# A perceiver kernel on eight cores: setup and the first batch split in two parts by heads, with half of the first part's query placements issued from ScalarE

## The chip, the cores and the metric

The kernel runs on the eight cores of one Trainium2 chip, each with 4 of the 32 batches; the cores exchange nothing. The metric is the device time in microseconds of the slowest core. The engines are TensorE (PE, matmuls into the eight PSUM banks), VectorE (DVE), ScalarE (ACT), GpSimd (POOL) and SyncE (SP, which issues transfers).

## What is computed

Two layers act on x (32 x 64 x 256) with a context of 32 x 1601 x 64. The change lies in the first operation, a cross attention with 16 heads and rotary keys:

```python
q_hk = (hidden_q @ Wq.T).reshape(b, s, H, K)
q_big = jnp.einsum('bshk,hkq->bshq', q_hk, w_kc_q)
kv_rope = kv_c * cos[None] + _rotate_half(kv_c) * sin[None]
q_r = jnp.einsum('bshq,hqr->bhsr', q_big, W_qr)
k_r = jnp.einsum('bld,hdr->bhlr', kv_rope, W_kr)
scores = jnp.einsum('bhsr,bhlr->bhsl', q_r, k_r)
attn = jax.nn.softmax(scores, axis=-1)
ctx_c = jnp.einsum('bhsl,bld->bhsd', attn, kv_rope)
ctx_lat = jnp.einsum('bhsd,hkd->bshk', ctx_c, w_kc_kv)
out = ctx_lat.reshape(b, s, H * K) @ Wo.T
```

Behind it stand a self attention, a sparse feed-forward block, a second cross attention, a second self attention and a mixture of experts, each added to x.

## The kernel before

**Setup** joins weights first, so that a query is one product of the normalised x and the joined weight, and a key is the rotated context itself. For the 16 heads, as 8 pairs (a head of the lower and one of the upper half): `join_qr(n)` multiplies w_qr and w_kc (n = 0, 1, each over 4 pairs), `join_kr` multiplies by w_kr for all, `query_job(n)` by wq (n = 0 to 3, two pairs each), `turn_to_query(n)` turns the result, `queries(n, i)` makes the queries of two pairs for all four batches. ScalarE copies them from PSUM as a float16 high part (`query_copy`), VectorE makes the low part (`query_lows`). `out_job(n)` joins the output weights, `join_weights(0)` and `join_row(0)` those of the self attention behind. The keys of a batch are rotated (`rope_products` on VectorE, `rope_sum`), split in high and low (`key_highs`, `key_lows`), turned on TensorE (`turn_keys`) and copied (`copy_keys`).

Queries have to change partitions before scores can use them: SyncE waits for all four `query_high`, issues four transfers q_both<-q_hi (L630), waits for all `query_low` and issues two more, q_shift<-lows (L634). All scores of all batches wait for the six (`query_placed`).

**Maxima.** The softmax is shifted by a maximum over high parts: per batch 16 items (`find_max` on TensorE into m_bank, two alternating buffers, `take_max` on VectorE L1002), then `shift` on VectorE, `shift_rows` (L1421) on TensorE and `shift_copy` (L774) on ScalarE. Batch 0's 16 items stand in setup and read q_hi directly; batch b+1's stand in the loop of batch b at the units MAX_U and read q_both.

**The batch loop.** 1601 keys are 13 tiles, and a batch has 26 units. In batches 0 to 2 a unit is half the heads of one tile, in batch 3 the first 13 units are all tiles for one part of the heads and the last 13 the other part (`unit`). Per unit TensorE makes a score (L1439, L1446) into one of two s_banks, ScalarE takes its exponential (L803; L805 in batch 3) into a ring of 7 probs buffers, TensorE multiplies by the keys (`values` L1461, `last_values` L1475), and the probabilities are summed over tiles: three adds per batch on VectorE (L1049), nine on GpSimd (L685), and 24 adds of half width on VectorE in batch 3 (L1063). `add_keys` (L1495) sums over partitions, VectorE inverts (L1020) and normalises (L1031), `hold` (L783) copies the values out of PSUM. All orders are written by hand: SETUP and the loop for TensorE, and a list of calls in each other engine's block. Every engine executes in order, and a wait stops all behind it. SyncE's queue loads in the order of the calls.

## Time and profile before

| | us |
|---|---|
| median of 2 runs | 278.09 (277.03 to 279.16) |
| the profiled execution | 278.62 |
| its span on the slowest core, core 0 | 276.7 |
| spans of the other cores | 272.4 to 275.2 |

The profile is of core 0. A span reaches from the first to the last instruction. A row of the timeline groups instructions of one line and engine that follow each other; in its brackets stands the idle time of the engine ahead of it and what ended it. The granted clock of TensorE is a share of 2.4 GHz (0.50 is 1.2 GHz). A float32 matmul stands as two records, and two matmuls on different halves of the array run beside each other. Stages: setup until the first exponential at 59.24 us, batches 0, 1, 2 and 3 from there, 90.5, 123.3 and 159.6 on, and what follows the cross attention from about 202 us to the end.

### The profile page before, as it was taken

How to read it: one execution, taken by the hardware profiler on the slowest of the kernel's cores; microseconds unless marked ns; L12 is line 12 of the kernel's file. 1: busy time of each engine (PE TensorE's matmuls, PEld its weight loads, DVE VectorE, ACT ScalarE, POOL GpSimd, SP SyncE). 2: the span in 40 equal slices, each digit the busy share in tenths (PEclk: the TensorE clock that was granted, in tenths of full speed). 3: DMA queues.
4: the chain of work that ended last, by engine and by line, in shares of the span. 5: the costliest groups of instructions: out<-in, count | busy, mean ns of one | idle time of the engine just before them, and what ended most of it. 6: DMA issues, size and time to landing. Idle time of an engine off the chain costs nothing.

```text
span 276.7 us, 4273 instructions; the slowest of 8 cores (272.4 to 276.7 us)
## 1 busy us (share of the span) xinstructions
PE 248.9 (90%) x1683; PEld 140.1 (51%) x1683; DVE 174.1 (63%) x263; ACT 121.9 (44%) x242; POOL 105.2 (38%) x58
## 2 busy tenths in 40 slices
PE   5459999989999899998899999959999789789896
PEld 1447655534444434433346455625587658545553
DVE  0005688839754999737992579994855464465254
ACT  1005443454555635466242685534452365342421
POOL 0000202020399986997079999000004200600523
PEclk9655899988999999999999999977999999999999
DMA  5999794997000100007960000000000000000001
GB/s 105 229 278 337 248 348 113 215 331 196 1 4 0 30 2 0 2 0 243 321 251 2 1 0 2 1 0 2 1 0 2 0 0 2 0 0 2 0 1 38
DMA packets 10564, 22.91 MB, mean 83 GB/s; under 512 B 2644, under 2 KB 6492, under 8 KB 9904
## 3 DMA queue, kind: packets, MB, share of 16 engines
q1 hardware_dynamic: 10544, 22.64, 28.3%
q8 instruction: 13, 0.21, 0.3%
q14 instruction: 7, 0.06, 0.1%
HBM read 19.98 MB, written 0.26 MB: 73 GB/s over the span
## 4 chain that ended last, share of the span: by engine, by line
PE 62%; DVE 16%; DMA 6%; issue 6%; ACT 5%; SPq 4%; DVEq 0%; ACTq 0%
PE v_bank L1461 9%; PE s_bank L1439 6%; PE s_bank L1446 5%; PE m_bank L1409 5%; DVE shared L1063 5%; DMA shared<-in_wkc 4%; DVE maxes L1002 3%; DVE shared L1049 3%; PE m_bank L1723 3%; PE v_bank L1475 3%; DMA q_shift<-lows 2%; PE w_bank L1506 2%; SPq L590 2%; PE s_bank L1354 1%; PE w_bank L1354 1%
## 5 line engine op out<-in xcount | busy, mean ns | idle before, releaser
L685 POOL TENSOR_TENSOR shared<-shared 128x1024 f32<-128x1024 f32 (+1 forms) x27 | 65.8, 2436 | 31.0 <-DVE shared L1049 24.1
L1002 DVE TENSOR_REDUCE maxes<-m_bank 128x1 f32<-128x801 f32 (+1 forms) x64 | 61.1, 981 | 23.4 <-PE m_bank L1409 20.0
L803 ACT ACTIVATE shared<-s_bank 128x512 f32<-128x512 f32 (+1 forms) x78 | 45.5, 597 | 49.0 <-PE s_bank L1446 48.9
L1439 PE MATMUL s_bank<-q_both,keys 128*64 128x512 f16 (+1 forms) x200 | 41.3, 394 | 1.6 <-ACT shared L803 0.8
L1446 PE MATMUL s_bank<-q_shift,keys 65*64 65x512 f16 (+1 forms) x200 | 40.7, 389 | 0.7 <-ACT q_shift L774 0.7
L1461 PE MATMUL v_bank<-shared,kv_area 128*64 128x512 f32 (+1 forms) x156 | 40.1, 593 | 0.0
L695 POOL TENSOR_TENSOR x_res<-x_res,turned_area 128x256 f32<-128x256 f32 x4 | 3.4, 838 | 73.4 <-DVE queries_area L200 73.4
L1409 PE MATMUL m_bank<-keys,q_both 128*64 128x512 f16 x192 | 25.3, 344 | 2.9 <-DVE maxes L1002 2.9
L1439 PEld LDWEIGHTS s_bank<-q_both,keys 128*64 128x64 f16 (+1 forms) x200 | 11.8, 110 | 26.6 <-issue 12.5
L568 POOL TENSOR_TENSOR kv_area<-rope 128x832 f32<-128x832 f32 x3 | 6.8, 2275 | 43.6 <-DVE rope L980 43.6
L1063 DVE TENSOR_TENSOR shared<-shared 128x512 f32<-128x512 f32 (+1 forms) x24 | 20.0, 835 | 3.5 <-ACT shared L805 2.0
L1446 PEld LDWEIGHTS s_bank<-q_shift,keys 65*64 65x64 f16 (+1 forms) x200 | 11.9, 112 | 14.8 <-issue 11.4
L805 ACT ACTIVATE shared<-s_bank 128x512 f32<-128x512 f32 (+1 forms) x26 | 15.2, 596 | 7.8 <-PE s_bank L1446 7.7
L1475 PE MATMUL v_bank<-shared,kv_area 128*64 128x256 f32 (+1 forms) x104 | 16.1, 410 | 2.6 <-ACT shared L783 2.6
L1409 PEld LDWEIGHTS m_bank<-keys,q_both 128*64 128x64 f16 x192 | 10.7, 113 | 15.0 <-DVE maxes L1002 5.3
L200 DVE TENSOR_SCALAR queries_area<-x_res,mv,root 128x256 f32<-128x256 f32 x10 | 11.5, 1153 | 9.3 <-ACT root L210 9.3
L1305 PE MATMUL m_bank<-shared 96*64 96x128 f32 x64 | 7.9, 428 | 7.8 <-DMA shared<-in_wkc 7.8
L1049 DVE TENSOR_TENSOR shared<-shared 128x1024 f32<-128x1024 f32 x9 | 13.7, 1518 | 0.0
L1461 PEld LDWEIGHTS v_bank<-shared,kv_area 128*64 128x64 f32 (+1 forms) x156 | 10.2, 136 | 5.8 <-ACT shared L803 1.2
L193 DVE BATCH_NORM_STATS2 stats<-x_res 128x6 f32<-128x256 f32 x12 | 5.0, 424 | 12.1 <-DMA x_res<-in_x 11.9
L1020 DVE RECIPROCAL w_bank<-w_bank 128x256 f32<-128x256 f32 x7 | 12.3, 1754 | 0.0
L1475 PEld LDWEIGHTS v_bank<-shared,kv_area 128*64 128x64 f32 (+1 forms) x104 | 7.8, 149 | 8.6 <-issue 4.4
(305 smaller groups left out, 381.5 us busy)
## 6 DMA issues: line engine op xcount, KB each, us to landing
wo<-in_wo SPq DMA_DIRECT2D x2, 2048.0 KB, 9.1
shared<-in_wq SPq DMA_DIRECT2D x4, 512.0 KB, 12.3
rope<-in_w SPq DMA_DIRECT2D x2, 1024.0 KB, 9.9
rope<-in_experts SPq DMA_DIRECT2D x1, 2048.0 KB, 16.3
shared<-in_wkc SPq DMA_DIRECT2D x4, 384.0 KB, 9.9
rope<-in_ctx SPq DMA_DIRECT2D x4, 384.0 KB
q_both<-q_hi SPq DMA_DIRECT2D x4, 256.0 KB, 5.4
rope<-in_turns SPq DMA_DIRECT2D x1, 832.0 KB, 9.6
```

Of the source, the lines that this page charges most:

```text
L685: pool.tensor_tensor(sums[b % 2][0:rows(k), :, :], sums[b % 2][0:rows(k), :, :], probs[k % RING][0:rows(k), :, :], ALU.add).then_inc(sum_a ...
L803: act.activation(probs[k % RING][0:rows(t), half, :], s_bank[u % 2][0:rows(t), :], ACT.Exp).then_inc(exp_done, 1)
L805: act.activation(last_probs(u)[0:rows(t)], s_bank[u % 2][0:rows(t), :].rearrange("p (e c) -> p e c", e=2), ACT.Exp).then_inc(exp_done, 1)
L1002: dve.tensor_reduce(maxes[:, g, part:part + 1], m_bank[k][:, 0:end - first], AX.X, ALU.max).then_inc(max_taken, 1)
L1020: dve.reciprocal(w_bank[:, cols], w_bank[:, cols]).then_inc(inverted, 1)
L1049: dve.tensor_tensor(sums[b % 2][0:rows(k), :, :], before[0:rows(k), :, :], probs[k % RING][0:rows(k), :, :], ALU.add).then_inc(sum_added[b ...
L1063: dve.tensor_tensor(out, before, last_probs(u)[0:rows(t)], ALU.add).then_inc(sum_added[b % 2], 1)
L1409: last = pe.matmul(m_bank[k][both_rows(c), col:col + w], q_both[:, n, HH * r + 2 * pair + c, :], k_both[n][:, keys_at], start=True, stop=True)
L1439: pe.matmul(part, k_both[b][:, keys_at], unit_queries(q_both[:, b, :, :], b, u), start=True, stop=False)
L1446: last = pe.matmul(part, k_one[b][0:DC + 1, keys_at], unit_queries(q_shift[0:DC + 1, b, :, :], b, u), start=False, stop=True)
L1461: last = pe.matmul(v_bank[both_rows(half), :], kv[b][0:rows(t), t, :], probs[t % RING][0:rows(t), half, :], start=(t == 0), stop=(t == KT ...
L1475: last = pe.matmul(v_bank[both_rows(half), held_cols(b + part)], kv[b][0:rows(t), t, :], last_probs(u)[0:rows(t), half, :], start=(t == 0) ...
```

## The change

- **Loads.** w_qr and w_kc become one tensor `qk` of four blocks with 6 KB per row, loaded in two pairs: blocks 0 and 1 first, 2 and 3 behind wq 0 and 1. wkr goes to a place of its own. Turns are stored once per pair of columns (half the bytes). The zero rest of the context and the row of ones are written by GpSimd instead of loaded. Keys 0 come ahead of wq, keys 1 at the end of the weights; wo and the loads behind it come after all placements.
- **Setup** does part 0 of the heads first (pairs 0 to 3: half of both joins, jobs 0 and 1, queries 0 and 1), then maxima 0 to 7, which are those of part 0, beside the second half of the joins, jobs 2 and 3 and queries 2.
- **Placements** are now 12 of half the size, six per part. Part 0's are issued by SyncE (3) and ScalarE (3, behind the copy of queries 1), part 1's all by SyncE after the copy of queries 3.
- **Batch 0** has the units of batch 3: 13 tiles for part 0, then 13 for part 1. It takes in queries 3 (unit 1), maxima 8 to 15 in the wide form (units 6 to 12, ahead of which stands the wait for part 1's placements), a second shift row, keys 1 (unit 13), the output jobs (units 14 to 17, all in bank W), and batch 1's 16 maxima (units 14 to 25). `join_weights(0)` and `join_row(0)` go into batch 1 (units 18 and 20).
- **Sums.** In batches 0 and 3 two halves of one part are added at a time (`part_add`, PART_ADDS): 6 and 7 adds. In batch 0 all are GpSimd's, in batch 3 VectorE's.

The rest renumbers semaphores for the two parts. The diff, cut to its core:

```diff
+PARTED = (0, B - 1)
...
+FIRST_LAG = 2
+FIRST_VALUES = {5: (0, 1), 6: (2, 3), 7: (4, 5)} | {u: (u - FIRST_LAG,) for u in range(8, UNITS)}
+FIRST_REST_U = {1: UNITS - 2, 3: UNITS - 1}
+FIRST_SUMS_U = 18
+FIRST_SUMS_REST_U = 8
+FILL_U, SECOND_MAX_U = 1, (6, 7, 8, 9, 10, 11, 12, 12)
+KEYS_ONE_U = 13
+FIRST_OUT_U = (14, 15, 16, 17)
+FIRST_MAX_U = (14, 15, 16, 17, 17, 18, 19, 19, 20, 21, 21, 22, 23, 23, 24, 25)
+JOIN_U = (18, 20)
+KEY_HIGH_ONE_U = 4
...
-SETUP = (("job", 0), ("job", 1), ("turn_job", 0), ("turn", 0), ("turn_job", 1), ("queries", 0), ("job", 2), ("max", 0), ("max", 1), ("queries", 1),
-         ("max", 2), ("job", 3), ("max", 3), ("turn_job", 2), ("max", 4), ("turn_job", 3), ("max", 5), ("queries", 2), ("max", 6), ("max", 7),
-         ("queries", 3), ("max", 8), ("max", 9), ("out", 0), ("max", 10), ("out", 1), ("max", 11), ("turn", 1), ("max", 12), ("out", 2), ("max", 13),
-         ("max", 14), ("out", 3), ("max", 15))
-LOWS_MAX = (3, 7, 9)
+SETUP = (("job", 0), ("turn_job", 0), ("job", 1), ("turn", 0), ("turn_job", 1), ("queries", 0), ("max", 0), ("max", 1), ("queries", 1), ("max", 2),
+         ("join_qr", 1), ("max", 3), ("max", 4), ("join_kr", 1), ("max", 5), ("job", 2), ("max", 6), ("turn_job", 2), ("job", 3), ("max", 7), ("turn_job", 3),
+         ("queries", 2))
+LOWS_MAX = (2,)
...
-    return divmod(u, 2) if b < B - 1 else (u % KT, u // KT)
+    return (u % KT, u // KT) if b in PARTED else divmod(u, 2)
...
+PART_ADDS = (((3, "first", 0), (5, "both", 2), (7, "both", 3), (9, "both", 4), (11, "both", 5), (12, 0, 6)),
+             ((17, "first", 7), (17, 1, 6), (19, "both", 9), (21, "both", 10), (23, "both", 11), (24, 0, 12), (25, 1, 12)))
+STAGE_ADDS = (len(PART_ADDS[0]), len(PART_ADDS[1]), ADDS, ADDS, len(PART_ADDS[0]), len(PART_ADDS[1]))
...
+        QR_BANK, KR_BANKS = (M0, S0), ((M1, M1 + 1), (S0, S1))
+        TO_QUERY_BANK = (M0, M0 + 1, S0, S1)
+        FILL_BANK = (W, V, W, V)
...
+        def place_high(engine, part, halves):
+            pairs = slice(HH // 2 * part, HH // 2 * part + HH // 2)
+            engine.wait_ge(query_high, FILLS // 2 * part + FILLS // 2)
+            for e in halves:
+                heads = slice(HH * e + pairs.start, HH * e + pairs.stop)
+                for to in range(2):
+                    engine.dma_start(q_both[DC * to:DC * to + DC, :, heads, :], q_hi[DC * e:DC * e + DC, :, pairs, :]).then_inc(query_placed[part], 16)
+        def place_low(engine, part, halves):
+            pairs = slice(HH // 2 * part, HH // 2 * part + HH // 2)
+            engine.wait_ge(query_low, FILLS // 2 * part + FILLS // 2)
+            for e in halves:
+                heads = slice(HH * e + pairs.start, HH * e + pairs.stop)
+                engine.dma_start(q_shift[0:DC, :, heads, :], q_lo[DC * e:DC * e + DC, :, pairs, :]).then_inc(query_placed[part], 16)
...
-            for n in range(4):
-                load_query_weights(n)
-                if n == 1:
-                    sp.dma_start(x_res[:, :, :], a["x"].rearrange("(t p) d -> p t d", p=P)).then_inc(x_in, 16)
-            sp.dma_start(q_both_wkr(q_both), a["wkr"]).then_inc(wkr_in, 16)
+            load_query_weights(0)
+            load_query_weights(1)
+            sp.dma_start(x_res[:, :, :], a["x"].rearrange("(t p) d -> p t d", p=P)).then_inc(x_in, 16)
+            sp.dma_start(wkr, a["wkr"]).then_inc(wkr_in, 16)
+            sp.dma_start(turns, a["turns"]).then_inc(turns_in, 16)
+            load_keys(0)
             sp.dma_start(ident[:, :], a["ident"]).then_inc(ident_in, 16)
             sp.dma_start(ident16[:, :], a["ident16"]).then_inc(ident_in, 16)
-            sp.dma_start(turns, a["turns"]).then_inc(turns_in, 16)
-            load_keys(0)
             load_wq(0)
             load_wq(1)
-            load_keys(1)
+            load_query_weights(2)
+            load_query_weights(3)
             load_wq(2)
             load_wq(3)
-            for b in range(B):
-                sp.dma_start(k_one[b][DC:DC + 1, 0:L], a["key_ones"]).then_inc(consts_in, 16)
+            load_keys(1)
+            place_keys(0)
+            place_high(sp, 0, (0,))
+            place_low(sp, 0, (0,))
             sp.dma_start(wkv, a["wkv"]).then_inc(out_weights_in, 16)
+            load_keys(2)
+            place_high(sp, 1, (0, 1))
+            place_low(sp, 1, (0, 1))
+            sp.dma_start(wo[:, :, :], a["wo"]).then_inc(out_weights_in, 16)
             for name in JOIN_FIRST:
                 sp.dma_start(own[name][tuple(slice(None) for _ in own[name].shape)], a[name]).then_inc(join_first_in, 16)
-            place_keys(0)
-            sp.dma_start(wo[:, :, :], a["wo"]).then_inc(out_weights_in, 16)
-            load_keys(2)
             load_keys(3)
-            sp.wait_ge(query_high, FILLS)
-            for e in range(2):
-                for to in range(2):
-                    sp.dma_start(q_both[DC * to:DC * to + DC, :, HH * e:HH * e + HH, :], q_hi[DC * e:DC * e + DC, :, :, :]).then_inc(query_placed, 16)
-            sp.wait_ge(query_low, FILLS)
-            for e in range(2):
-                sp.dma_start(q_shift[0:DC, :, HH * e:HH * e + HH, :], q_lo[DC * e:DC * e + DC, :, :, :]).then_inc(query_placed, 16)
...
+            for n in range(len(PART_ADDS[0])):
+                part_add(pool, 0, 0, n)
+            rope_sum(pool, 2)
+            for n in range(len(PART_ADDS[1])):
+                if n == 3:
+                    key_lows(pool, 2)
+                part_add(pool, 0, 1, n)
...
+            copy_qr(0)
             invert_deviation(act, ln0_steps, 0, mv[:, :, :], root[:, :], eps[:, :])
-            job(2)
-            job(3)
+            copy_kr(0)
             act.wait_ge(cols_ready, 1)
             act.activation(y_cols, bank[S0].rearrange("p (c t) -> p c t", c=2), ACT.Copy).then_inc(cols_copied, 1)
+            copy_query_job(0)
             key_highs(0)
-            job(TO_QUERY)
-            job(TO_QUERY + 1)
+            copy_query_job(1)
+            copy_to_query(0)
             copy_keys(0)
+            copy_to_query(1)
             query_copy(0)
             query_copy(1)
-            job(TO_QUERY + 2)
-            job(TO_QUERY + 3)
+            place_high(act, 0, (1,))
+            copy_qr(1)
+            place_low(act, 0, (1,))
+            copy_kr(1)
+            copy_query_job(2)
             copy_to_query(2)
+            copy_query_job(3)
             copy_to_query(3)
-            key_highs(1)
             query_copy(2)
-            query_copy(3)
-            job(TO_OUT)
-            job(TO_OUT + 1)
-            copy_keys(1)
-            job(TO_OUT + 2)
-            job(TO_OUT + 3)
             shift_copy(0)
...
+                    if b == 0:
+                        if u == FILL_U:
+                            query_copy(3)
+                        if u == KEY_HIGH_ONE_U:
+                            key_highs(1)
+                        if u == KEYS_ONE_U - 1:
+                            shift_copy(1)
+                        if u == FIRST_KEY_HIGH_U:
+                            key_highs(2)
+                        if u in FIRST_OUT_U:
+                            copy_out_job(FIRST_OUT_U.index(u))
...
+            for i in range(FIRST_MAXES):
                 if i in LOWS_MAX:
                     query_lows(1 + LOWS_MAX.index(i))
                 take_max(0, i)
             shift(0)
+            rope_products(1)
+            query_lows(2)
+            query_lows(3)
+            for i in range(FIRST_MAXES, MAXES):
+                take_max(0, i)
+            shift(1)
+            copy_keys(1)
             rope_products(2)
...
-                    if u % KT:
-                        last_add(u)
+                    for part in range(2):
+                        for n, (at, _, _) in enumerate(PART_ADDS[part]):
+                            if at == u:
+                                part_add(dve, b, part, n)
...
+                wide = n > 0 or i >= FIRST_MAXES
...
+                if n == 0 and i == FIRST_MAXES:
+                    pe.wait_ge(query_placed[1], 16 * 6)
...
+                    pe.wait_ge(query_placed[0], 16 * 6)
+                    pe.wait_ge(to_query_copied, FILLS)
+                if b == 0 and u == KT:
+                    pe.wait_ge(query_placed[1], 16 * 6)
...
+            for u in range(UNITS):
+                score(0, u)
+                if u == FILL_U:
+                    for i in range(2):
+                        queries(FILLS - 1, i)
+                for i in range(FIRST_MAXES):
+                    if SECOND_MAX_U[i] == u:
+                        find_max(0, FIRST_MAXES + i)
+                for i in range(MAXES):
+                    if FIRST_MAX_U[i] == u:
+                        find_max(1, i)
+                for v in FIRST_VALUES.get(u, ()):
+                    part_values(0, v)
+                if u == KEYS_ONE_U - 1:
+                    shift_rows(1)
+                if u == KEYS_ONE_U:
+                    turn_keys(1)
+                if u in FIRST_OUT_U:
+                    out_job(FIRST_OUT_U.index(u))
+                if u == FIRST_SUMS_U:
+                    add_keys(0)
+                if u == SHIFT_U + 1:
+                    shift_rows(2)
+            pe.wait_ge(max_taken, MAXES * 2)
+            turn_keys(2)
+            for b in range(1, B):
...
+                        if b == 1 and u in FIRST_REST_U:
+                            part_values(0, FIRST_REST_U[u])
+                        if b == 1 and u == FIRST_SUMS_REST_U:
+                            add_keys(1)
+                        if b == 1 and u == JOIN_U[0]:
+                            join_weights(0)
+                        if b == 1 and u == JOIN_U[1]:
+                            join_row(0)
```

## Rows read from the trace of the kernel before

**Rows 1.** The page's head: span, and busy time per engine.

```profile
span 276.7 us, 4273 instructions; the slowest of 8 cores (272.4 to 276.7 us)
...
PE 248.9 (90%) x1683; PEld 140.1 (51%) x1683; DVE 174.1 (63%) x263; ACT 121.9 (44%) x242; POOL 105.2 (38%) x58
```

**Rows 2.** Windows: length; PE, PEld, DVE, ACT, POOL busy (instructions); granted clock; DMA share; GB/s.

```profile
59.80:89.90 30.10, 30.02 (x227) 13.56 (x229) 18.70 (x20) 16.47 (x28) 15.78 (x7) 0.94 0.26 74
...
159.00:189.50 30.50, 27.41 (x188) 15.29 (x186) 25.34 (x24) 15.99 (x35) 14.13 (x7) 0.90 0.00 1
```

**Rows 3.** Timeline of TensorE in setup: start, us, line, tiles, idle before.

```profile
9.87 1.98 PE L1305 MATMUL m_bank<-shared 96*64 96x128 f32 x16 [4.40 <-DMA shared<-in_wkc]
...
19.16 1.98 PE L1305 MATMUL m_bank<-shared 96*64 96x128 f32 x16 [0.54 <-DMA shared<-in_wkc]
21.06 3.68 PE L1317 MATMUL m_bank<-q_both,out_area 64*128 64x64 f32 x32
...
26.00 3.68 PE L1331 MATMUL m_bank<-shared,out_area 128*64 128x256 f32 x16 [0.21 <-ACT out_area L743]
...
31.40 1.99 PE L1354 MATMUL w_bank<-turned_area,queries_area 128*128 128x256 f32 x8
...
34.34 0.85 PE L1412 MATMUL m_bank<-keys,q_hi 64*128 64x512 f16 x4
```

**Rows 4.** Timeline: an output job, and the first exponential of batch 1.

```profile
46.48 1.08 PE L1367 MATMUL s_bank<-wo,mixed 128*64 128x256 f32 x8
...
90.49 1.08 ACT L803 ACTIVATE shared<-s_bank 128x512 f32<-128x512 f32 x2 [1.24 <-PE s_bank L1446]
```

**Rows 5.** Windows of 2 us, columns as in rows 2.

```profile
10.00:12.00 2.00, 1.85 (x16) 1.45 (x16) 0.00 (x0) 0.00 (x0) 0.00 (x0) 0.50 1.07 223
20.00:22.00 2.00, 2.00 (x22) 1.67 (x18) 0.00 (x0) 0.79 (x3) 0.00 (x0) 0.50 1.04 383
48.00:50.00 2.00, 2.00 (x22) 1.14 (x22) 1.77 (x3) 0.80 (x2) 0.00 (x0) 1.00 0.98 182
60.00:62.00 2.00, 2.00 (x14) 0.87 (x14) 0.00 (x0) 1.44 (x3) 0.00 (x0) 0.60 1.09 377
```

**Rows 6.** Timeline of all engines around the placements.

```profile
46.04 3.67 SPq L630 DMA_DIRECT2D q_both<-q_hi  x4
...
49.76 2.45 SPq L634 DMA_DIRECT2D q_shift<-lows  x2
...
57.71 1.01 ACT L774 ACTIVATE q_shift<-m_bank 1x1024 f16<-1x1024 f32 x1 [3.71 <-DMA q_shift<-lows]
...
59.24 1.08 ACT L803 ACTIVATE shared<-s_bank 128x512 f32<-128x512 f32 x2
```

**Rows 7.** The placements' lines L630 and L634: duration of an issue, time to landing.

```profile
L630 SPq DMA_DIRECT2D q_both<-q_hi x4: 617/748/1430, 46.0 to 48.3; - x4
...
DMA to landing us min/median/max: 3.4/5.4/5.9
...
DMA to landing us min/median/max: 5.9/6.2/6.6
```

**Rows 8.** Timeline of batch 3: VectorE's lateness and who waits for it.

```profile
160.64 6.11 DVE L200 TENSOR_SCALAR queries_area<-x_res,mv,root 128x256 f32<-128x256 f32 x1 [3.68 <-ACT root L210]
166.66 11.38 DVE L1063 TENSOR_TENSOR shared<-shared 128x512 f32<-128x512 f32 x10
...
184.03 0.38 ACT L783 ACTIVATE shared<-v_bank 128x256 f32<-128x256 f32 x1 [2.73 <-DVE mixed L1031]
...
184.56 1.98 PE L1475 MATMUL v_bank<-shared,kv_area 128*64 128x256 f32 x8 [2.58 <-ACT shared L783]
```

**Rows 9.** The page's costliest groups: GpSimd's adds and VectorE's maxima.

```profile
L685 POOL TENSOR_TENSOR shared<-shared 128x1024 f32<-128x1024 f32 (+1 forms) x27 | 65.8, 2436 | 31.0 <-DVE shared L1049 24.1
L1002 DVE TENSOR_REDUCE maxes<-m_bank 128x1 f32<-128x801 f32 (+1 forms) x64 | 61.1, 981 | 23.4 <-PE m_bank L1409 20.0
```

**Rows 10.** The rope products' line L980: duration min, median, max.

```profile
L980 DVE TENSOR_TENSOR rope<-rope x4: 1883/1892/3325, 23.6 to 90.8; 128x1664 f32<-128x1664 f32 x4
```

More of the change, by code:

```diff
@@ L429, in bass_perceiver_two_layers @@
         query_low = sem("query_low")
-        query_placed = sem("query_placed")
+        query_placed = [sem(f"query_placed{part}") for part in range(2)]
         max_ready = sem("max_ready")
@@ L1280, in _ @@
                     take_max(b + 1, i)
-                shift(b + 1)
+                shift(b + 2)
                 if b + 2 < B:
@@ L1484, in add_keys @@
                 pe.wait_ge(ones_made, 2)
-                if n == 0:
+                if b == 0:
+                    pe.wait_ge(job_copied, JOBS)
+                else:
+                    pe.wait_ge(norm_done, stage - 1)
                     pe.wait_ge(joined_copied, 1)
-                else:
-                    pe.wait_ge(norm_done, n)
-                if n == 2:
-                    pe.wait_ge(x_added, 1)
-                cols = held_cols(n)
-                for half in range(2):
-                    last = pe.matmul(w_bank[both_rows(half), 0:cols.stop - cols.start], ones[:, :], sums[b % 2][:, half, cols], start=True, stop=True)
+                    pe.wait_ge(rows_made, 1)
@@ new lines, in add_keys @@
+                if stage == 3:
+                    pe.wait_ge(x_added, 1)
+                total = sums[stage % 2]
+                if b in PARTED:
+                    at = QC // 4 * part if b == 0 else 0
+                    for turn in range(2):
+                        for half in range(2):
+                            last = pe.matmul(w_bank[both_rows(half), at:at + QC // 4], ones[:, :], total[:, half, QC // 4 * turn:QC // 4 * turn + QC // 4],
+                                             start=(turn == 0), stop=(turn == 1))
+                else:
+                    for half in range(2):
+                        last = pe.matmul(w_bank[both_rows(half), :], ones[:, :], total[:, half, :], start=True, stop=True)
```

346 lines of the change are left out of this document (187 added, 159 removed).

## The prediction, made before the changed kernel ran

> **What bounds the kernel now.** I read the page first: TensorE is busy in 90% of the span [rows 1]. Then the stages: from 59.8 to 89.9 us (batch 0) TensorE is busy 30.02 of 30.10 us, but in batch 3 27.41 of 30.50 [rows 2]. So work moved into batch 0 or 1 is paid in full, and only idle or slow TensorE time can be won. That lies in three places. First, the start: the first product runs at 9.87 us and the fourth group only at 19.16, each when its weights land; the 16 products of 26.00, two jobs, take 3.68 us, where 8 of the same form at 46.48 take 1.08 [rows 3, 4]; the granted clock stood at 0.50, the lower level, in the windows of 10 and 20 us [rows 5]. Second, before the first exponential: SyncE begins the query placements at 46.04, the last lands near 57.6 (its issue at 49.76 to 52.21, landing 6.6 after the start of the second [rows 6, 7]), the shift row is copied at 57.71 and the first exponential starts at 59.24, with 3.71 us of ScalarE waiting on the placement [rows 6, 7]. Third, batch 3: VectorE's one normalisation of 160.64 ends 6.11 us later, its ten sums run 11.38 us without a gap, and ScalarE's copy of 184.03 waits 2.73 us for VectorE's product and TensorE 2.58 us for that copy [rows 8].
>
> **A shorter way to the first score.** The new order needs, for its first part, two of four joined-weight loads, x, wkr, turns (half as large) and keys 0 before wq. By the shapes in the code, 3.7 MB then stand up to wq 1 instead of 5.3 MB. Early small rows moved at 223 GB/s and large ones at 383 [rows 5]; the new joined weights have 6 KB rows, for which I take 350 GB/s from 2.3 us on, and 0.8 MB more under way than first-in-first-out gives, as before (9.87 us against 0.59 MB). Landings: weights 0 at 6.3, weights 1 at 8, x 9.3, keys 0 12.8, wq 0 15, wq 1 16.5, weights 2 and 3 18.3 and 20.
>
> TensorE: joined weights 1.98 us each (the duration of 9.87 [rows 3]) to 10.3; copy, half of the second join (half of 3.68) to 13.1; transposes to 14.6; job 0 15.0 to 16.9, its copy to 17.6, turn 0 to 18.3, job 1 to 20.2, keys 0 to 21.3 (their low halves wait for ScalarE, which copies job 0 first, until 19.5), turn 1 to 21.9, queries 0 to 25.6 at the slow pace, or 23.9 at the 1.99 of 31.40 [rows 3]. Maxima 0 and 1 start at 26.4 instead of 34.34, 8 us earlier. Behind them stand queries 1 and 2 (2 x 2.0), six maxima (6 x 0.4), the second half of both joins (2.0 and 1.0 at full pace), jobs 2 and 3 (2 x 1.1), two turns (2 x 0.65), a half shift row (0.3), some 13 us, and 2.5 us of waits for ScalarE's copies in between: 41.9. With the shift copy (0.6, half of 1.01) the first exponential starts near 43.3, **15.9 us earlier**. Bounds 39 (loads 1 us earlier, full pace from job 0 on, fewer copy waits) and 46 (slow pace kept through queries 1 and the second joins).
>
> **The two queues.** Part 0's six placements are all issued after the copy of queries 1 (29.7). A placement takes SyncE 0.62 to 1.43 us to issue [rows 7]; no row shows one issued by ScalarE, so that stands for it too: two highs cost 1.2 to 2.9 us, between the copy of queries 1 and the copy of the joined weights, which are not ready before 32.1. So it is hidden, or costs 0.5 us at the upper end; the low one (1.3) lies beside TensorE's second join. What waits behind them on ScalarE is copy_qr(1), copy_kr(1), then job 2. Six issues by one queue (6.1 us [rows 6]) and landing (6.6) would end at 42.4, by two queues near 38.5; the score wants them at 41.9. So the split is worth 0.5 us at most. The Trainium skill, DMA: Bandwidth & Descriptors, section Issuing engines are not separate DMA queues, says that using several issuing engines only saves the time to initiate: by it the gain is that of the issues, 3 us on the placements alone, and no transfer is quicker.
>
> **What batch 0 takes on.** Eight maxima, an estimate of 0.35 us each (pairs of 512 and 289 columns at 2.4 GHz, 0.33): 2.8. Queries 3: 2.0. Four output jobs (1.08 at 46.48 [rows 4], chained 1.05): 4.2. Keys 1, 13 small transposes: an estimate of 0.9. Sums of part 0 by ones, four 256-column products in pairs: 0.9. Another shift row: 0.3. Together 11.1 on 29.5 us (31.25 from first exponential to first exponential [rows 4, 6], less 1.7 for a stretch at a granted clock of 0.60 [rows 5]). Values and scores are as many columns as before.
>
> Then the new waits. (1) Units 0 to 5 have no maxima, so ScalarE's 0.6 us exponentials pace them: 1.2 us. (2) **Part 1's placements.** Queries 3 are issued after score 1, copied at 46.3; then six DMAs from SyncE alone. TensorE reaches maximum 8 (unit 6) at 49.2 and waits there, in order, for all six. Before, six placements of 256 KB took from 46.04 to 57.6 = 11.6 us [rows 6, 7]. They are now half as large with as many rows (512 instead of 1024 bytes). Floor: six issues at 0.62 and the shortest landing, 3.4: 7.1 us. Ceiling: 11.6. In the trace 1 KB rows moved at 182 GB/s and big ones at 383 [rows 5], that is 90 ns per row and engine of which about half goes with the bytes; I take 8.6, landed at 54.9: **5.7 us of stall**, bounds 4.2 and 8.7. Behind that wait stand all scores of batch 0 and so every exponential and sum. (3) At unit 12 the second half of the maxima must be read (0.98 each [rows 9]), negated, turned and copied before unit 13: 2 us. (4) The first maximum of batch 1 waits for VectorE's key copy, 0.7 us, and the last one stands just ahead of its shift row: 0.9 us.
> Walked unit by unit this gives 49.6 us instead of 31.25, so **plus 18.3** (11.1 + 5.7 + 1.2 + 2.0 + 1.6 = 21.6, less 1.7 of slow clock and 1.6 where waits overlap the two values left for batch 1).
>
> VectorE: 24 reductions of 0.98, rope products of 1.89 (3.33 beside GpSimd [rows 10]), three small ones: 33 us of 49.6, hidden. GpSimd: batch 0's sums are now all its own, nine full at 2.44 [rows 9] and four half ones, 27 us, and with two rope sums and two key lows (832 columns each beside an add's 1024) 34 us of 49.6; each slot of the ring is added before it is wanted, by up to 1 us at the start of batch 1. If that cover goes, exponential and TensorE wait for GpSimd, 1 to 3 us. The memsets and the smaller turns lie beside the weight loads: nothing.
>
> **Batch 1** gets join_weights (as many products of the same form as a round of queries, 1.99 [rows 3]) and join_row (half as many, 0.9): **plus 2.9**.
>
> **Batch 3** sums on VectorE in 6 and 7 adds instead of 24 of half width. Part 0's twelve (ten of them 11.38 us, with their waits [rows 8]) become five full ones, by columns 1.4 each at most, and one half: under 7.7. VectorE then reaches the normalisation by unit 14 in time, and the wait of 2.58 us at 184.56 [rows 8] goes: **minus 2.6**; floor of the gain 0, if the lock of GpSimd's long sums (6.11 us at 160.64) only moves; ceiling 4, with the slow clock around it. The Trainium skill, SBUF — State Buffer, section Who interferes with whom, says that a VectorE operation with two SBUF inputs and a GpSimd one exclude each other for a whole instruction; by that rule fewer, wider adds are also fewer waits, and the 6.11 us row agrees that one may wait for several.
>
> **Sum.** 278.6 (the profiled execution, span 276.7 [rows 1] and 1.9 around it; the median of the two runs is 278.1) - 15.9 + 18.3 + 2.9 - 2.6 = 281.3. **I predict 281 us.**
>
> **Rivals.**
> *A: slow through the stall.* Placements land 11.6 us after their first issue, as before, and the idle TensorE comes back at the low clock, as it did at 60 us after waiting for placements (granted 0.60 over 60 to 62 us, mostly the lower level [rows 5]). Plus 3.0 and plus 1.7: 286. For it: the number of rows is unchanged. Against: half the bytes, and fewer loads beside them. It decides (over 2% slower) from a landing 10.9 us after the copy of queries 3, at full clock.
> *B: the head start is larger.* First exponential at 39.5 and placements in 7.1 us: 281.3 - 3.8 - 1.5 = 276. For it: TensorE has products from 6 us on and may be at full pace in jobs 0 and 1. Against: 26.00 ran at the slow pace although TensorE had been at work, with gaps, since 9.87 [rows 3].
> *C: the moved work is covered.* The output jobs and joins fall into waits that I count apart (the stall cannot take them, since they stand behind it, but the reads of units 12 to 14 can), and batch 3 gains 4: B and 4 to 5 us more, 271. Against: batch 0 is solid TensorE [rows 2].
> *D: the split by heads gives nothing and takes nothing:* head start and moved work cancel, the stall is near 3 us: 278.5. It is part of the forecast's range.
>
> **How the numbers follow.** Forecast with D (277.5 to 283.5) 0.42, A 0.29, B 0.17, C 0.12. About 2% (272.5 and 283.7) is what a measurement of this kernel can tell from no change. C gives faster most of its 0.12 and B a little more: 0.16. A and the forecast's upper edge give slower 0.31. Same: 0.53. The range takes B and most of C and A: 272 to 288. The likeliest case's own range is 278 to 284.
>
> **What would show each step.** First exponential at 43 (39 to 46). TensorE's wait at the first wide maximum of batch 0 (unit 6), 5.7 us, ended by a placement; its absence would break the largest term. Granted clock after it. First exponential of batch 1 at 93. ScalarE's waits in setup behind its three DMA issues. VectorE's sums of batch 3 ended before unit 14 and no 2.6 us hole there. I am wrong if the head start is under 12 or over 20 us, or if GpSimd holds the ring up.

## The result and the profile after

| | us | to the kernel before |
|---|---|---|
| changed kernel | 281.0 to 283.6 (5 of 11 executions) | 1.0177 [1.0124, 1.0230] |
| the same once more (`c4_changed_again`) | 282.4 (median of 6) | 1.0163 [1.0125, 1.0202] |
| predicted | 281.0, range 272 to 288 | |

In the other six executions, the profiled one among them (299.0), two or four cores ran at a lower mean granted clock (in the profiled one 0.88 to 0.90 where the other four had 0.96 to 1.00), and ratios leave such executions out. Rows of that profile are from core 3, one of the other four; stages are compared on the eight cores of `c4_changed_again`. A stage reaches from one first exponential to the next:

| stage | before, median core (core 0, the slowest) | after, median core | after, core 2 | after, core 5 (slowest) | forecast of the difference |
|---|---|---|---|---|---|
| setup, to the first exponential | 59.1 (59.2) | 44.0 | 43.9 | 45.7 | -15.9 |
| batch 0 | 29.6 (31.3) | 50.3 | 47.6 | 51.4 | +18.3 on 31.3 |
| batch 1 | 32.8 (32.8) | 35.3 | 35.3 | 35.3 | +2.9 |
| batch 2 | 36.3 (36.3) | 34.2 | 34.2 | 34.2 | 0 |
| batch 3, first to last exponential | 38.4 (40.4) | 35.4 | 35.4 | 35.4 | -2.6 |
| from there to the end | 76.8 (76.7) | 77.5 | 77.5 | 77.5 | 0 |

Setup in the profile of the changed kernel, timeline of TensorE on core 3 (start, us, line, tiles, idle before):

```profile
5.84 1.25 PE L1431 MATMUL m_bank<-shared 96*64 96x128 f32 x16 [0.35 <-DMA shared<-in_qk]
...
16.28 1.98 PE L1452 MATMUL m_bank<-shared,out_area 128*64 128x256 f32 x8 [2.13 <-DMA shared<-in_wq]
...
20.00 1.98 PE L1452 MATMUL m_bank<-shared,out_area 128*64 128x256 f32 x8
...
23.71 1.89 PE L1477 MATMUL w_bank<-turned_area,queries_area 128*128 128x256 f32 x8
...
26.38 0.84 PE L1539 MATMUL m_bank<-keys,q_hi 64*128 64x512 f16 x4 [0.78 <-ACT q_hi L890]
```

Against [rows 3]: the first product comes 4 us earlier, the first maximum 8 us earlier (forecast: 26.4). On the way two misses cancel: job 0 starts at 16.28 and not at 15.0, since wq 0 lands later than forecast, and queries 0 take 1.89 us at 23.71 where the walk had the slow pace, some 3.7 us. The 20.00 row still runs at the lower level's pace (1.98 us where [rows 4] have 1.08), the 23.71 row no longer. The issues of the placements and the first exponential on ScalarE's timeline, same core:

```profile
29.82 1.37 ACTq L634 DMA_DIRECT2D q_both<-q_hi  x2
32.29 0.60 ACT L847 ACTIVATE out_area<-s_bank 128x512 f32<-128x512 f32 x1 [2.51 <-PE s_bank L1431]
32.30 0.60 ACTq L643 DMA_DIRECT2D q_shift<-lows  x1
...
43.25 1.09 ACT L928 ACTIVATE shared<-s_bank 128x512 f32<-128x512 f32 x2 [0.50 <-PE s_bank L1578]
```

ScalarE's two issues lie in 2.51 us in which it waits for TensorE, as forecast. The first exponential at 43.25 (forecast 43.3) waits for the shift row and for no placement: the 3.71 us of [rows 6] are gone.

The two queues did not bring the placements in sooner. Time to landing of the two low placements of part 0, core 3: in the changed kernel, where ScalarE issues the second at 32.30 behind a load of wkv by SyncE (31.83), and then in `a1_all_sync`, where SyncE issues both ahead of that load:

```profile
DMA to landing us min/median/max: 4.1/5.8/7.4
```

```profile
DMA to landing us min/median/max: 2.8/2.8/2.8
```

From the first issue to the last landing part 0's six took 7.6 to 10.9 us with two queues (24 cores of three profiles of the changed kernel) and 5.9 to 6.1 us with one (the eight cores of `a1_all_sync`). Both are in time: with two queues the last one still landed 1 us or more ahead of the first score on every core.

Part 1's placements, on SyncE's timeline and then on TensorE's:

```profile
46.23 2.55 SPq L634 DMA_DIRECT2D q_both<-q_hi  x4
48.83 1.26 SPq L643 DMA_DIRECT2D q_shift<-lows  x2
```

```profile
52.48 0.53 PE L1536 MATMUL m_bank<-keys,q_both 128*64 128x512 f16 x4 [3.25 <-DMA q_shift<-lows]
...
63.55 0.38 PE L1552 MATMUL m_bank<-ident,neg_max 128*1 128x128 f16 x4 [1.41 <-DVE neg_max L1139]
...
64.61 0.41 PE L1578 MATMUL s_bank<-q_shift,keys 65*64 65x512 f16 x2 [0.34 <-ACT q_shift L897]
...
67.36 0.53 PE L1536 MATMUL m_bank<-keys,q_both 128*64 128x512 f16 x4 [0.53 <-DVE keys L1147]
```

The predicted stall is there, but 3.25 us long, not 5.7: six issues took 3.86 us and the last placement was in 6.1 us after the first issue (52.35 less 46.23), where I took 8.6 and called 7.1 the floor. What the stall costs depends on the core. Windows of `c4_changed_again`, columns as in [rows 2], core 2 and then core 5:

```profile
50.00:54.00 4.00, 1.06 (x12) 0.87 (x14) 0.49 (x1) 0.47 (x1) 3.86 (x3) 1.00 1.02 221
54.00:58.00 4.00, 4.00 (x43) 2.84 (x41) 2.48 (x3) 1.54 (x3) 3.86 (x2) 1.00 1.06 352
```

```profile
54.00:58.00 4.00, 3.25 (x18) 1.90 (x20) 0.99 (x1) 0.00 (x0) 3.81 (x2) 0.50 0.83 279
58.00:62.00 4.00, 4.00 (x30) 2.48 (x28) 1.60 (x2) 1.19 (x2) 2.34 (x1) 0.69 0.88 285
...
70.00:75.00 5.00, 4.91 (x39) 2.69 (x37) 3.16 (x3) 1.19 (x2) 0.29 (x1) 0.66 0.19 43
```

All eight cores wait 3.06 to 3.20 us. Behind it five of them fall towards the lower level (granted 0.50 to 0.70 from 54 to 58 us). Behind the waits near unit 12 these five fall once more, and so do two of the other three (0.58 and 0.67 from 66 to 70 us); core 2 alone never falls in batch 0. So batch 0 takes 47.6 us on core 2 and 48.8 to 52.0 on the others.

### The profile page after: what moved, and what is told of

Same layout as the page of the kernel before. It is cut to its first block, busy times and chain, and to the rows that moved or that the text cites. A ratio compares the mean times of both kernels' runs of the same rounds, so it can differ in the third digit from the quotient of the medians.

```text
span 296.9 us, 4446 instructions; the slowest of 8 cores (273.4 to 296.9 us)
## 1 busy us (share of the span) xinstructions
PE 270.3 (91%) x1771; PEld 153.6 (52%) x1771; DVE 165.4 (56%) x249; ACT 121.9 (41%) x245; POOL 113.0 (38%) x70
## 3 DMA queue, kind: packets, MB, share of 16 engines
q1 hardware_dynamic: 9848, 21.75, 25.9%
## 4 chain that ended last, share of the span: by engine, by line
PE 79%; ACT 6%; DVE 5%; DMA 4%; SPq 3%; issue 2%; DVEq 0%
PE v_bank L1589 9%; PE s_bank L1572 9%; PE s_bank L1578 8%; PE m_bank L1536 8%; PE v_bank L1606 8%; DMA shared<-in_wq 3%; PE m_bank L1863 2%; PE w_bank L1647 2%; PE w_bank L1632 1%; PE w_bank L1491 1%; PE m_bank L1452 1%; PE v_bank L1477 1%; PE m_bank L1768 1%; PE w_bank L1477 1%; PE w_bank L1790 1%
## 5 line engine op out<-in xcount | busy, mean ns | idle before, releaser
L1130 DVE TENSOR_REDUCE maxes<-m_bank 128x1 f32<-128x801 f32 (+1 forms) x64 | 62.2, 986 | 44.1 <-PE m_bank L1536 40.4
L776 POOL TENSOR_TENSOR shared<-shared 128x1024 f32<-128x1024 f32 (+1 forms) x18 | 42.3, 2350 | 34.6 <-ACT shared L926 33.4
L1572 PE MATMUL s_bank<-q_both,keys 128*64 128x512 f16 (+1 forms) x200 | 45.8, 434 | 0.9 <-ACT shared L928 0.6
L1578 PE MATMUL s_bank<-q_shift,keys 65*64 65x512 f16 (+1 forms) x200 | 45.3, 431 | 0.9 <-ACT q_shift L897 0.9
L1536 PE MATMUL m_bank<-keys,q_both 128*64 128x512 f16 x224 | 32.1, 378 | 3.5 <-DMA q_shift<-lows 3.1
L1606 PE MATMUL v_bank<-shared,kv_area 128*64 128x256 f32 (+1 forms) x208 | 34.1, 425 | 0.0
L1589 PE MATMUL v_bank<-shared,kv_area 128*64 128x512 f32 (+1 forms) x104 | 32.0, 701 | 0.0
L1578 PEld LDWEIGHTS s_bank<-q_shift,keys 65*64 65x64 f16 (+1 forms) x200 | 13.1, 121 | 15.9 <-issue 9.9
L1606 PEld LDWEIGHTS v_bank<-shared,kv_area 128*64 128x64 f32 (+1 forms) x208 | 16.1, 152 | 9.5 <-issue 1.0
L660 POOL TENSOR_TENSOR shared<-shared 128x1024 f32<-128x1024 f32 x7 | 16.5, 2353 | 2.5 <-ACT shared L928 1.9
L660 DVE TENSOR_TENSOR shared<-shared 128x1024 f32<-128x1024 f32 x7 | 10.0, 1431 | 4.3 <-ACT shared L928 4.2
L1589 PEld LDWEIGHTS v_bank<-shared,kv_area 128*64 128x64 f32 (+1 forms) x104 | 7.9, 156 | 5.0 <-ACT shared L926 1.0
L1863 PE MATMUL m_bank<-rope,queries_area 128*128 128x256 f32 (+1 forms) x28 | 9.5, 478 | 0.0
## 6 DMA issues: line engine op xcount, KB each, us to landing
wo<-in_wo SPq DMA_DIRECT2D x2, 2048.0 KB, 10.9
```

What stands on the lines that cost most here:

```text
L660: last = engine.tensor_tensor(total, total, probs[k % RING], ALU.add)
L776: pool.tensor_tensor(sums[stage % 2][0:rows(k), :, :], sums[stage % 2][0:rows(k), :, :], probs[k % RING][0:rows(k), :, :], ALU.add).then_i ...
L1130: dve.tensor_reduce(maxes[:, g, part:part + 1], m_bank[k][:, 0:end - first], AX.X, ALU.max).then_inc(max_taken, 1)
L1536: last = pe.matmul(m_bank[k][both_rows(c), col:col + w], q_both[:, n, HH * r + 2 * pair + c, :], k_both[n][:, keys_at], start=True, stop=True)
L1572: pe.matmul(part, k_both[b][:, keys_at], unit_queries(q_both[:, b, :, :], b, u), start=True, stop=False)
L1578: last = pe.matmul(part, k_one[b][0:DC + 1, keys_at], unit_queries(q_shift[0:DC + 1, b, :, :], b, u), start=False, stop=True)
```

## Experiments

The twelve runs were made on three chips, four on each; a difference in us is only taken within a chip or between stages at full clock. "Base" is the run with later maxima (`a3`, again as `c1`).

**The same kernel again** (`a0_again`, no edit).

> The changed kernel once more, as the base of this group. Both theories: 280 to 283 us, 1.0 to 2.3% over the kernel before. If the slower cores are those whose TensorE came back at the low clock after the wait at maximum 8 (theory of the clock), cores at full clock in units 6 to 26 of batch 0 end 2 to 3 us earlier than the others, and those at full clock no later than the kernel before.

286.4 us, ratio 1.0254 [1.0215, 1.0293], more than expected. Batch 0 took 47.9 to 48.1 us on cores 1, 2, 3 and 6, which kept a granted clock of 1.00 behind the wait and near unit 12, and 49.5 to 54.2 us on the other four, of which cores 0, 5 and 7 fell right behind the wait (0.50 to 0.76 in a window of 4 us) and core 4 later. On this chip the clock also stood at 0.81, between the two levels, in stretches of batch 0 and later.

**Everything from SyncE** (`a1_all_sync`): the part of the title that concerns ScalarE.

```diff
-            place_high(sp, 0, (0,))
-            place_low(sp, 0, (0,))
+            place_high(sp, 0, (0, 1))
+            place_low(sp, 0, (0, 1))
...
-            place_high(act, 0, (1,))
-            place_low(act, 0, (1,))
```

> Part 0's six placements all from SyncE. Theory of the path: the first exponential of batch 0 waits for ScalarE's and TensorE's setup work, not for placements, so it stays within 0.5 us of 43.3 and the time within 0.5 us of the base. Rival: the split between the queues is what lets the first score start; then the first exponential comes 2 to 3 us later, and so does the end.

285.3 us, ratio 1.0188 [1.0138, 1.0237], which overlaps that of `a0_again` on the same chip; the first exponential at 41.2 to 45.5 us over the cores (median 43.5) against 42.5 to 46.2 (43.7). No gain of the split can be seen, and the placements land sooner without it, as shown above.

**Part 1 from two queues** (`a2_part1_two_queues`): half of part 1's six placements from ScalarE, behind the copy of queries 3.

> Part 1's placements too are halved between SyncE and ScalarE. Theory of the stall: six issues by SyncE take 3.9 us of the 6.2 us to landing; by two queues 2.1, so the wait at maximum 8 (3.25 us) falls to about 1.5 us and the time by 1 to 2 us, if ScalarE's own issues (1.9 us) do not hold the exponentials of units 2 to 5 by as much. Rival: the transfers themselves are the limit, the last landing stays at 52.4 and the time is the base's or worse by the delayed exponentials.

No gain: 287.2 to 319.6 us in six executions, median 290.8, too uneven for a ratio. The four odd cores show one reason. Core 7, timeline of ScalarE:

```profile
46.12 1.41 ACTq L634 DMA_DIRECT2D q_both<-q_hi  x2
47.58 0.60 ACT L928 ACTIVATE shared<-s_bank 128x512 f32<-128x512 f32 x1 [1.49 <-issue]
```

and of TensorE:

```profile
48.23 0.41 PE L1575 MATMUL s_bank<-q_both,keys 128*64 128x512 f16 x2 [1.78 <-ACT shared L928]
...
52.31 0.53 PE L1539 MATMUL m_bank<-keys,q_both 128*64 128x512 f16 x4 [1.45 <-DMA q_shift<-lows]
```

The stall of 3.1 us became two, 1.78 and 1.45: the issues that SyncE was spared stand in front of an exponential. The first half of batch 0 took 21.75 to 21.86 us on the odd cores, as before the edit (21.7 without a low clock). The four even cores show the other reason, core 4:

```profile
61.17 0.88 PE L1539 MATMUL m_bank<-keys,q_both 128*64 128x512 f16 x4 [7.82 <-DMA q_shift<-lows]
```

On each of them ScalarE's low placement, with wo issued by SyncE right behind its own half, took 9.7 to 11.1 us to land (4.6 to 4.7 on the odd cores), the stall was 5.85 to 7.82 us, and the first half of batch 0 took 29.1 to 31.3. That wo delayed it, and why on even cores alone, was not tried.

**Later maxima** (`a3_second_maxima_later`, on another chip `c1_later_maxima_again`): maxima 8 to 15 of batch 0 at units 9 to 12 instead of 6 to 12, so that the placements have landed.

```diff
-FILL_U, SECOND_MAX_U = 1, (6, 7, 8, 9, 10, 11, 12, 12)
+FILL_U, SECOND_MAX_U = 1, (9, 9, 10, 10, 11, 11, 12, 12)
```

> Maxima 8 to 15 moved from units 6 to 12 to units 9 to 12, two in each, so that TensorE scores units 6 to 8 while the placements land. Theory of the stall: the wait of 3.25 us at unit 6 goes; VectorE's eight reductions of 0.99 us from 52.5 on then set unit 13, whose exponential comes at 62.5 to 63.5 instead of 65.1: 1.5 to 2.5 us less time, and fewer cores at the low clock. Rival: nothing is won, as the maxima and their shift row end unit 12 as late as before.

280.2 us beside 286.4, ratio 1.0015 [0.9982, 1.0048]: 6 us, more than the 1.5 to 2.5 that the stall alone was to give. In the set with a common base:

> The run with the later maxima once more, now on the same chip as the other three of this set, as their base. Theory (the wait for part 1's placements and the low clock behind it are what the change loses): 5 to 6 us faster than the changed kernel on this chip, ratio 1.000 to before. In batch 3 26 half-steps take 35.4 us on all cores, against 39.3 on most cores with the narrow additions. Rival: the earlier difference belongs to the other chip, then it lies within 2 us of the changed kernel.

> The changed kernel as it is, on the chip of the other three. Theory: ratio 1.018 to 1.025, with TensorE waiting 3.2 us at the first wide maximum on every core and the low clock behind it on some. Rival (chip): ratio under 1.01 here.

275.1 us (0.9896 [0.9855, 0.9937]) against 282.4 for the changed kernel (1.0163): **7.3 us from one line**. The first half of batch 0 takes 19.2 us on all eight cores, the second 25.9; core 2 of the changed kernel, at full clock, had 21.66 and 25.94. So 2.4 us come from the stall itself and 3.8 us in batch 0 on the slowest core (51.4 less 2.4 less 45.2) from the low clock that goes with it. Most of the remaining 1 us is where the slowest core starts: its first exponential was at 45.7 there and at 44.9 here. Windows of `c1_later_maxima_again`, core 5, the ones in which core 5 above stood at 0.50 and 0.69:

```profile
54.00:58.00 4.00, 3.58 (x32) 1.54 (x30) 3.96 (x5) 1.11 (x3) 3.71 (x3) 1.00 0.98 318
58.00:62.00 4.00, 2.40 (x24) 1.02 (x20) 2.11 (x4) 1.06 (x3) 3.86 (x2) 1.00 0.78 260
```

TensorE's waits of 1.26, 0.34 and 0.53 us at units 12 to 14 are all still there, and no core falls behind them here or in `b1` and `b2` on a third chip. Behind the stall seven cores did fall there; what makes the difference is not shown. That the ratio was 1.0015 on the first chip and 0.9896 on the other goes with the granted clock: there the second half of batch 0 took 26.2 to 29.0 us and batches 1 and 2 took 36 and 37, at a mean of 0.81 from 140 to 150 us on core 1, here 25.9, 35.3 and 34.2 at 1.00.

**The stall made longer** (`b3_part1_held`).

```diff
+            sp.wait_ge(exp_done, 6)
             place_high(sp, 1, (0, 1))
```

> The changed kernel, in which SyncE issues part 1's six placements only after the sixth exponential of batch 0 (about 3.5 us later). Theory: TensorE's stall at the first wide maximum grows one for one, from 3.2 to about 6.7 us, and the low clock behind it falls on more cores and lasts longer, so 3.5 to 6 us are added: 290 to 292 us where the changed kernel had 286.4 (ratio 1.038 to 1.045). Rival: only the stall counts and the clock is as before the stall: exactly plus 3.5. Second rival: the maxima wait for VectorE at unit 12 anyway and take up part of it: plus 2 or less.

No ratio came of it (286.6 to 317.3 us); cores 2, 3, 6 and 7, whose later batches take as long as those of `c4_changed_again`, can be read. Core 3, TensorE and then its windows:

```profile
57.07 0.88 PE L1537 MATMUL m_bank<-keys,q_both 128*64 128x512 f16 x4 [6.20 <-DMA q_shift<-lows]
```

```profile
54.00:58.00 4.00, 0.93 (x6) 0.71 (x8) 0.02 (x1) 0.00 (x0) 2.97 (x2) 0.72 0.82 170
58.00:62.00 4.00, 4.00 (x22) 2.31 (x20) 1.76 (x2) 0.60 (x1) 0.79 (x1) 0.50 0.89 270
```

The stall is 3.1 us longer (6.20) and the first half of batch 0 takes 26.1 to 27.5 us on the four cores: 4.4 to 5.8 more than the 21.7 of core 2 above, and none of them keeps its clock. Even the least of them is over the 3.1 us of the longer stall, so that VectorE's maxima absorb nothing that can be seen; the rest goes with the clock.

**The sums of batch 3 as before** (`b1_last_adds_as_before`, base with 24 additions of half width on VectorE and one product by ones per half).

```diff
+LAST_ADDS = tuple(tuple((u, "pair" if u == KT * part + 1 else u % 2, u // 2) for u in range(KT * part + 1, KT * part + KT)) for part in range(2))
-STAGE_ADDS = (len(PART_ADDS[0]), len(PART_ADDS[1]), ADDS, ADDS, len(PART_ADDS[0]), len(PART_ADDS[1]))
+STAGE_ADDS = (len(PART_ADDS[0]), len(PART_ADDS[1]), ADDS, ADDS, ADDS, ADDS)
...
```

> The run with the later maxima (ratio 1.0015), in which batch 3's sums go back to 24 half-width additions on VectorE, one behind each exponential, and one 256-column product by ones per half instead of two. Theory of the prediction: the fewer, wider additions are worth 2.6 us in batch 3, so this run is slower by 2.6 (282.8 us where the base has 280.2, ratio 1.011), VectorE's normalisation ends later and a wait of about 2.6 us stands at ScalarE's and TensorE's work behind it near unit 17 to 19. Rival: the 2.4 us that batch 3 is shorter come from something else (where batch 3 starts, the lock between VectorE and GpSimd at its start), then the time stays within 0.5 us of the base.

278.0 us, ratio 1.0039 [1.0007, 1.0070], where the base had 0.9896 on another chip. Up to batch 3 the stages are those of `c1` (19.2, 25.9, 35.3, 34.2 us); batch 3 takes 37.8 us on two cores and 39.3 to 39.4 on six, against 35.4. VectorE and TensorE, core 2:

```profile
166.07 10.60 DVE L671 TENSOR_TENSOR shared<-shared 128x512 f32<-128x512 f32 x9
```

```profile
183.19 1.74 PE L1613 MATMUL v_bank<-shared,kv_area 128*64 128x256 f32 x8 [2.57 <-ACT shared L916]
```

That is the hole of [rows 8] again, 2.57 to 2.59 us on all eight cores. What it costs depends on the clock, as with the stall. Windows behind it, core 2 (39.4 us) and core 4 (37.8 us):

```profile
184.00:186.00 2.00, 2.00 (x11) 0.97 (x8) 1.18 (x2) 0.03 (x1) 0.00 (x0) 0.50 0.00 0
```

```profile
185.00:187.00 2.00, 2.00 (x18) 1.34 (x16) 1.68 (x4) 0.62 (x2) 0.00 (x0) 1.00 0.00 0
```

On the six cores with the longer batch 3 a window of 2 us behind the hole stands at 0.50 to 0.55, the two others stay at 1.00. The kernel before shows the same: cores 0, 1, 5 and 6 fall to 0.50 and take 39.1 to 40.4 us, the other four do not and take 37.7 to 37.8. So within batch 3 the wide additions are worth 2.4 us where the clock holds and 3.9 where it falls. What follows is 0.8 us longer with them (77.5 us against 76.7), which leaves 1.6 to 3.2 us.

**Small joins** (`b2_small_joins`): the base with the products of `join_weights(0)` and `join_row(0)` 32 columns wide.

> The run with the later maxima, in which the six products of join_weights(0) and join_row(0) in batch 1 are 32 columns wide instead of 256 (so most of the joined weights of self-attention 0 are not computed; the output is not the reference's). Theory: TensorE is solid in batch 1, so the joins are paid in full: seven eighths of 2.9 us go, minus 2.5 us, all in batch 1 between units 18 and 20 (277.7, ratio 0.992). Rival: the 2.5 us by which batch 1 is longer are not the joins but the last values of batch 0, its sums and the slow clock, then minus 1 or less.

274.4 us, ratio 0.9877 [0.9835, 0.9920]. Batch 1 went from 35.3 (`c1`) to 33.9 us, so 1.4 and not 2.5, and batch 2 from 34.2 to 34.8. TensorE, core 5, and the same two groups in `b4_combined`, which has them whole:

```profile
110.17 1.08 PE L1659 MATMUL w_bank<-wo,wv 128*128 128x32 f32 x8
...
113.70 0.63 PE L1676 MATMUL w_bank<-wo,bv 128*128 128x32 f32 x4
```

```profile
109.69 1.99 PE L1657 MATMUL w_bank<-wo,wv 128*128 128x256 f32 x8
...
114.14 1.13 PE L1674 MATMUL w_bank<-wo,bv 128*128 128x256 f32 x4
```

Whole, the joins cost 3.1 us (forecast 2.9); what the expectation had wrong is that a product with an eighth of the columns takes an eighth of the time: it took over half. Batch 2 is the more instructive part. In it VectorE adds once while GpSimd may still be at the previous batch's sums. VectorE before (core 1), with `b2` (core 5), and after (core 3):

```profile
126.03 3.15 DVE L1049 TENSOR_TENSOR shared<-shared 128x1024 f32<-128x1024 f32 x1
```

```profile
126.95 1.80 DVE L1182 TENSOR_TENSOR shared<-shared 128x1024 f32<-128x1024 f32 x1
```

```profile
131.01 1.22 DVE L1182 TENSOR_TENSOR shared<-shared 128x1024 f32<-128x1024 f32 x1
```

GpSimd's last sums end at 128.10, 127.67 and 130.34 in the three: the first two additions are held until then, the third begins after it. In the first two TensorE then waits for VectorE's maxima, after the change not at all:

```profile
130.13 0.53 PE L1409 MATMUL m_bank<-keys,q_both 128*64 128x512 f16 x4 [1.66 <-DVE maxes L1002]
```

```profile
129.71 0.53 PE L1536 MATMUL m_bank<-keys,q_both 128*64 128x512 f16 x4 [0.32 <-DVE maxes L1130]
```

So the longer batch 1 gives GpSimd time to finish, and 2.1 of the 2.5 us that it costs come back in batch 2. `b2` shows it in small: 1.4 us shorter there, 0.6 us longer here.

**Output jobs in the waits** (`b4_combined`, `c3_combined_again`, and `c2_out_jobs_earlier` with the split kept): base, wo loaded ahead of part 1's placements, the four output jobs at units 12 to 15, the first ahead of the shift row. In the first two SyncE also issues all of part 0's placements, by the edit of `a1`.

```diff
-FIRST_OUT_U = (14, 15, 16, 17)
+FIRST_OUT_U = (12, 13, 14, 15)
...
+            sp.dma_start(wo[:, :, :], a["wo"]).then_inc(out_weights_in, 16)
             place_high(sp, 1, (0, 1))
             place_low(sp, 1, (0, 1))
-            sp.dma_start(wo[:, :, :], a["wo"]).then_inc(out_weights_in, 16)
...
                 if u == KEYS_ONE_U - 1:
+                    out_job(0)
                     shift_rows(1)
...
-                if u in FIRST_OUT_U:
+                if u in FIRST_OUT_U[1:]:
```

> The run with the later maxima, all six placements of part 0 from SyncE, wo loaded ahead of part 1's placements, and the output jobs at units 12 to 15 instead of 14 to 17, the first of them ahead of the second shift row, where TensorE waits 1.3 us for the maxima, the second behind keys 1. Theory: two of four output jobs (1.05 us each) fall into waits of 1.3, 0.3 and 0.5 us around units 12 to 14, minus 1.5 us, and nothing from the one queue: 278.7, ratio 0.997. Rival: ScalarE's two copies of the jobs (0.7 us each) delay the shift row's copy, so nothing is won: 280.

> The combined run with part 0's placements split between SyncE and ScalarE again, so the run with the later maxima plus wo ahead of part 1's placements and the output jobs at units 12 to 15. Theory: the output jobs fall into the waits of units 12 to 14 and are worth 1.5 us and more, the split nothing: the same as the combined run within 0.3%, ratio 0.986 to 0.992. Rival: the combined run was quick because all placements come from SyncE, then this one lies with the later maxima alone (ratio 1.000).

> The combined run once more on this chip: all placements from SyncE, later maxima, wo and the output jobs earlier. Theory: ratio 0.986 to 0.992, the fastest of the set or equal to the run with the split. Rival: the first result belongs to its chip, then ratio 0.995 to 1.000.

In the order of the expectations: 274.4 us (0.9861 [0.9803, 0.9918]), 274.2 with the split (0.9876 [0.9845, 0.9907]) and 273.6 without it (0.9854 [0.9808, 0.9901]); base 275.1 on the chip of the last two. The second half of batch 0 goes from 25.9 to 24.4 us on all cores: 1.5 us, as expected. In the times it is 0.9 to 1.5 us, and the intervals overlap that of the base (0.9896 [0.9855, 0.9937]). TensorE around unit 12, `c1` and then `c2`, core 5:

```profile
60.34 0.38 PE L1552 MATMUL m_bank<-ident,neg_max 128*1 128x128 f16 x4 [1.26 <-DVE neg_max L1139]
```

```profile
59.45 1.03 PE L1491 MATMUL w_bank<-wo,mixed 128*64 128x256 f32 x8
60.87 0.38 PE L1552 MATMUL m_bank<-ident,neg_max 128*1 128x128 f16 x4 [0.40 <-DVE neg_max L1139]
```

The split between the queues shows no gain here either (274.2 with, 273.6 without). The version without it is faster than both kernels: 1.5% under the one before, 8.8 us under the changed one on the same chip.

## Why the prediction came out near

The time was right, 281.0 against 281.0 to 283.6, but as a sum of misses that cancel, and that is luck. From core 0 before to core 5 after, each the slowest of its profile, the stages of the table above changed by -13.5, +20.1, +2.5, -2.0, -5.0 and +0.7 us, together +2.8. The forecast had -15.9, +18.3, +2.9, 0, -2.6 and 0, together +2.7.

- **Head start, -15.9: right** (-15.1 by the median cores; the slowest core started later). On core 3 the walk was out by less than 0.1 us at the first maximum and at the first exponential; at the first maximum that was luck, since the late landing of wq 0 and the earlier full pace cancel.
- **The two queues, at most 0.5 us: right in the time, wrong in the landings.** Two comparisons show no gain, and the three ScalarE issues are hidden in setup. But I had six placements in at 42.4 by one queue and at 38.5 by two; on core 3 they were in at 36.2 by one (`a1`) and at 39.7 by two. No transfer was quicker with two queues, the last one was slower, and nothing of the issuing time that they save reached the last landing. In batch 0, where the placements are waited for, two queues would not be hidden (`a2`).
- **Part 1's placements, stall 5.7 us: wrong**, it measured 3.06 to 3.25. The step that failed is the landing of 8.6 us, and under it the floor of 7.1. A time to landing counts from the start of its issue, so that six issues and the shortest landing of [rows 7] make 5 x 0.62 + 3.4 = 6.5 us; I had counted the last issue twice, here and in the 42.4 above. And the 3.4 us, taken from rows of 1 KB, were 2.5 to 2.9 for these of 512 bytes. I had split a row's time in halves by guess and kept the old landing as the bound. With 3.1 for 5.7 my walk gives 47.0 us for batch 0; core 2 took 47.6. So the 11.1 us of moved work and the small waits were right in their sum.
- **The clock behind the waits: left out of the sum**, which even took 1.7 us off for the low clock of the kernel before. I put it in rival A alone, tied to a landing past 10.9 us, as if a short stall could not bring it. It came with 3.1 us, on seven of eight cores at one place or another, and since the time is that of the slowest core it is paid: up to 4.4 us in batch 0 (52.0 against 47.6). `a3` and `c1` show it with the stall taken away, `b3` with it made longer. So the change is slower by 1.6 to 1.8% (2.5% on the first chip) through the clock of rival A, without A's late landing; that A's own 286 came on one chip (286.4) says nothing for its mechanism.
- **Joins, +2.9: right as a term** (3.1), +2.5 in batch 1. That 2.1 us come back in batch 2 was not foreseen: I looked at GpSimd's load in batch 0 and at the end of it, but not at who is held by its last sums one batch later, though [rows 9] show it with 65.8 us of them.
- **Batch 3, -2.6: right in place, too small for the slowest core.** The hole itself is worth 2.4 us; the low clock behind it, which core 0 shows (0.50 from 184 to 190 us), makes it 5.0 there, past my ceiling of 4. The 0.8 us that come on behind the cross attention had no term. VectorE's 6.11 us normalisation of [rows 8] is still there, as the floor's reason said, but the sums behind it are through in time.
- **Rivals B and C.** B did not happen: the full pace was not yet there in jobs 0 and 1. C's cover does not come by itself; with the output jobs moved to the waits it is 1.5 us.

## What to carry to other kernels

When a split start is paid for with a wait in the middle of solid TensorE work, price the wait twice: its length, and the low clock that can follow it on the slowest of all cores. Here that was up to 4.4 us behind a wait of 3.1 us, and 1.6 us or more behind one of 2.6 us. Put the consumer of a transfer a few units later than it could run, if it has slack, before looking for a faster transfer or another queue; then fill the waits that remain with work that nobody waits for. A second queue saved issues and not landings here. And an issue on an engine that feeds the critical path is free only in a stretch where that engine waits anyway.

## What was unexpected of the hardware

- Placements of 128 KB in rows of 512 bytes, all from SyncE (part 1 of the changed kernel), landed in 2.5 to 2.9 us; those of 256 KB in rows of 1 KB had taken 3.4 to 6.6 [rows 7]. One issued by ScalarE beside a load by SyncE took 5.1 to 8.4 us in setup.
- After the same wait of 3.1 us, reached at a granted clock of 1.00 on every core, five cores of eight were granted 0.50 to 0.70 and three 1.00, in one execution of one program. After a wait of 2.6 us in batch 3 it was six of eight (`b1`).
- Eight records of 32 columns took 1.08 us and eight of 256 columns 1.99, both at full clock.
- One VectorE addition of 1024 columns took 1.22, 1.80 or 3.15 us, by how long GpSimd's running sums still had to go. The Trainium skill, SBUF — State Buffer, section Who interferes with whom, says that a VectorE operation with two inputs in SBUF and a GpSimd operation that reads SBUF shut each other out. The three rows agree: the two held ones end 1.1 us behind GpSimd's last sum.
